# First two tiles in groups of 256 features, x's squares added on VectorE, output weights' squares on ScalarE

**Profiler page.** One profiled execution on the slowest core, in us unless ns is written; L12 is line 12 of the kernel. 1 busy time (PEld: TensorE's weight loads), 2 busy tenths in 40 slices (PEclk: granted clock), 3 DMA queues, 4 the chain that ended last, 5 costly groups with the idle time before them and its releaser, 6 DMA issues.

```text
span 626.6 us, 9345 instructions; the slowest of 8 cores (623.0 to 626.6 us)
## 1 busy us (share of the span) xinstructions
PE 598.2 (95%) x2832; PEld 271.9 (43%) x2832; DVE 432.5 (69%) x689; ACT 196.9 (31%) x368; POOL 370.9 (59%) x337
## 2 busy tenths in 40 slices
PE   3799999999998999999999999999999999999995
PEld 1244444455543444444444444444444444444442
DVE  1275923466889887777777778777777859785775
ACT  0244424456672222322322332232230014400243
POOL 9201999400001156999999999999813596523950
PEclk9999999999998999999999999999999999999998
DMA  8999361555410011133234224133431929883433
GB/s 100 161 168 256 113 219 41 192 196 189 165 51 0 2 67 69 35 127 135 72 114 161 75 86 159 49 112 134 159 138 48 319 104 310 314 283 114 189 134 135
DMA packets 28209, 86.07 MB, mean 137 GB/s; under 512 B 2432, under 2 KB 9600, under 8 KB 24832
## 3 DMA queue, kind: packets, MB, share of 16 engines
q1 hardware_dynamic: 19568, 54.27, 25.0%
q0 software_dynamic: 8448, 30.94, 19.1%
q10 hardware_dynamic: 144, 0.26, 0.1%
HBM read 60.82 MB, written 23.59 MB: 135 GB/s over the span
## 4 chain that ended last, share of the span: by engine, by line
PE 79%; DVE 6%; issue 4%; ACT 4%; DMA 4%; POOL 1%; DVEq 0%; ACTq 0%; POOLq 0%
PE P L560 44%; PE P L851 23%; PE P L295 6%; PE P L327 4%; DMA xf<-xfm 4%; DVE z L460 3%; ACT junk L430 2%; PE P L259 1%; ACT lnst L431 1%; POOL xf L80 1%; POOL proj L80 1%; PE P L360 1%; PE P L442 1%; DVE xsum L186 1%; ACT lnst L433 0%
## 5 line engine op out<-in xcount | busy, mean ns | idle before, releaser
L560 PE MATMUL P<-x1t,ring 128*128 128x512 bf16 x768 | 182.9, 380 | 4.5 <-DVE ebuf L579 3.0
L186 POOL TENSOR_TENSOR ring<-ring 128x512 bf16<-128x512 bf16 x120 | 135.2, 1160 | 13.3 <-DMA ring<-wgu 9.5
L560 PE MATMUL P<-xsum,ring 128*128 128x512 bf16 x576 | 141.0, 381 | 0.3 <-DVE xsum L186 0.3
L560 PEld LDWEIGHTS P<-x1t,ring 128*128 128x128 bf16 x768 | 74.9, 98 | 96.3 <-issue 7.8
L621 POOL TENSOR_TENSOR hact<-wbuf,hact 128x512 bf16<-128x512 f32 x24 | 27.8, 1160 | 124.7 <-ACT ebuf L575 76.4
L186 POOL TENSOR_TENSOR stage<-stage 128x512 bf16<-128x512 bf16 x60 | 70.8, 1215 | 43.8 <-DMA stage<-wd 41.9
L560 PEld LDWEIGHTS P<-xsum,ring 128*128 128x128 bf16 x576 | 56.5, 98 | 69.1 <-issue 2.5
L851 PE MATMUL P<-tbuf,hact 128*128 128x512 bf16 x384 | 83.7, 379 | 0.0
L295 PE MATMUL P<-xf,proj 128*128 128x512 bf16 x256 | 60.1, 394 | 14.5 <-DMA proj<-projT 13.1
L851 PE MATMUL P<-tbuf,sbuf 128*128 128x512 bf16 x288 | 62.8, 379 | 0.0
L575 ACT ACTIVATE ebuf<-P 128x512 f32<-128x512 f32 x48 | 28.2, 588 | 102.1 <-PE P L560 102.1
(11 more groups left out here) (83 smaller groups left out, 668.3 us busy)
## 6 DMA issues: line engine op xcount, KB each, us to landing
tbuf<-t_hbm SPq DMA_DIRECT2D x14, 1536.0 KB, 7.8
ring<-wgu POOLq DMA_DIRECT2D x12, 1024.0 KB, 5.3
xtok_sb<-xtok SPq DMA_DIRECT2D x16, 512.0 KB, 3.6
t_hbm<-stage SPq DMA_DIRECT2D x8, 896.0 KB, 5.0
stage<-wd POOLq DMA_DIRECT2D x12, 512.0 KB, 3.7
xf<-xfm POOLq DMA_DIRECT2D x16, 256.0 KB, 25.7
x_hbm<-x1k SPq DMA_DIRECT2D x16, 256.0 KB, 2.0
xres<-x_hbm SPq DMA_DIRECT2D x16, 256.0 KB, 6.6
```

The costliest lines, as they stand in the source:

```text
L186: out[o] = (p.mark(eng, lambda e: e.tensor_tensor(d, a, b, op), *toks, *behind),)
L560: fn = lambda e, dk=dk, lhsT=lhsT, rhs=rhs: e.matmul(bank(b), lhsT, rhs, start=(start and dk == 0), stop=(stop and dk == 3), skip_group_ch ...
```

**Timings so far.**

| what | value |
|---|---|
| median time | 631.14 us |
| profiled execution: time, span of its slowest core | 628.51 us, 626.6 us |
| TensorE (PE) busy | 598.2 us, 95% |
| VectorE (DVE) busy | 432.5 us, 69% |
| ScalarE (ACT) busy | 196.9 us, 31% |
| GpSimd (POOL) busy | 370.9 us, 59% |
| TensorE's share of the chain that ended last | 79% |
| first feature product starts | 9.60 us |
| first attention product starts | 113.66 us |

**Reference program.**

```python
def _rfs(xw, ab, AB, gs):
    dot_products = jnp.einsum('...d,rd->...r', xw, ab[:, None] * gs)
    correction = (0.5 * jnp.sum(xw * xw, axis=-1))[..., None] * (ab * ab)
    return 1.0 / math.sqrt(NUM_RFS) * AB * jnp.exp(dot_products - correction)
weights = _rfs(input_weights, xis, jnp.exp(xis), proj_matrix)   # 1024 outputs x 1024 features
feats = _rfs(x, xis, jnp.exp(xis), proj_matrix)                 # 16384 tokens x 1024 features
attn = jnp.einsum('bsr,or->bso', feats, weights)
x = _layernorm(x + attn, axis=-1)
h = jax.nn.silu(x @ wg.T) * (x @ wu.T)                          # int8-range weights, hidden 3072
x = _layernorm(x + h @ wd.T, axis=-1)
```

**Patch.** The second half of the projection matrix is loaded in two parts of 256 features each, with the second tile of x between them, and the products of tiles 0 and 1 follow in units of four or two feature blocks (`feat_part`). The squares of x are folded on VectorE from 4,096 to 1,024 columns before the norm's products. The squares of the output weights are taken by ScalarE, and the weights' norm stands in the middle of its unit. One small exponential is issued at the start.

```diff
@@ -146,6 +146,7 @@
 
     t_xis = p.dma("sync", "ld_xis", xisc[:, :], xisc_h[:, :])
     t_src = p.mark("vector", lambda e: e.memset(identsrc[:, :], 1.0))
+    t_zero = p.mark("vector", lambda e: e.memset(lnst[:, 0:8], 0.0))
     t_half = p.mark("vector", lambda e: e.memset(mhalf[:, :], -0.5))
     t_bias = p.mark("vector", lambda e: e.tensor_scalar_add(biasx[:, :], xisc[:, :], -LN32), t_xis)
 
@@ -158,6 +159,9 @@
     def load_x(t, k):
         o = t * 4096 + k * 1024
         ld_x[t, k] = load(f"ld_x{t}{k}", xf[:, o:o + 1024], xfm_h[:, o:o + 1024])
+
+    p.mark("scalar", lambda e: e.activation(lnst[:, 8:16], lnst[:, 0:8], AF.Exp), t_zero)
+
 
     def load_pj(g, k):
         o = g * 4096 + k * 1024
@@ -168,8 +172,22 @@
         load_pj(0, k)
     t_ident = p.mark("gpsimd", lambda e: e.affine_select(
         ident[:, :], identsrc[:, :], [[-1, 128]], OP.is_equal, 0.0, base=0, channel_multiplier=1), t_src)
+    for k in range(2):
+        load_pj(1, k)
     for k in range(4):
+        load_x(1, k)
+    for k in range(2, 4):
         load_pj(1, k)
+
+    def pj(rc, dk):
+
+        if rc < 4:
+            o = dk * 512 + rc * 128
+            return proj[:, o:o + 128], ld_pj[0, dk // 2]
+        h = rc // 2 - 2
+        o = 4096 + h * 2048 + dk * 256 + (rc % 2) * 128
+        return proj[:, o:o + 128], ld_pj[1, 2 * h + dk // 4]
+
     def sums(view, toks, plan):
 
 
@@ -209,7 +227,7 @@
         st_stage[s] = p.dma("gpsimd" if s < 4 else "sync", f"st_stage{s if s < 4 else 4}", t_hbm[:, :, s * 512:(s + 1) * 512],
                             stage[b][:, :].rearrange("p (k n) -> p k n", k=7), *stage_done[s])
 
-    for t in (1, 2, 3):
+    for t in (2, 3):
         for k in range(4):
             load_x(t, k)
     for k in range(4):
@@ -246,22 +264,25 @@
     t_sq = {}
 
     def norm_x(t):
+
         o = (t % 2) * 4096
+        half = []
         for k in range(2):
             a, b = k * 2048, (k + 1) * 2048
-            t_sq[t, k] = p.mark("vector", lambda e, a=a, b=b: e.tensor_tensor(
+            t_q = p.mark("vector", lambda e, a=a, b=b: e.tensor_tensor(
                 sqx[:, o + a:o + b], xf[:, t * 4096 + a:t * 4096 + b], xf[:, t * 4096 + a:t * 4096 + b], OP.mult),
                 ld_x[t, 2 * k], ld_x[t, 2 * k + 1], sq_read.get(t - 2))
+            half.append(p.mark("vector", lambda e, c=o + a: e.tensor_tensor(
+                sqx[:, c:c + 1024], sqx[:, c:c + 1024], sqx[:, c + 1024:c + 2048], OP.add), t_q))
+        t_sq[t] = p.mark("vector", lambda e: e.tensor_tensor(
+            sqx[:, o:o + 1024], sqx[:, o:o + 1024], sqx[:, o + 2048:o + 3072], OP.add), *half)
 
     def norm_x_mm(t, b):
         o = (t % 2) * 4096
-        for dk in range(DK):
-            fn = lambda e, dk=dk: e.matmul(
-                bank(b), mhalf[:, :], sqx[:, o + dk * 512:o + (dk + 1) * 512], start=(dk == 0), stop=(dk == DK - 1))
-            if dk < DK - 1:
-                p.run("tensor", fn, t_sq[t, dk // 4], t_half, freed[b])
-            else:
-                sq_read[t] = p.mark("tensor", fn)
+        p.run("tensor", lambda e: e.matmul(bank(b), mhalf[:, :], sqx[:, o:o + 512], start=True, stop=False),
+              t_sq[t], t_half, freed[b])
+        sq_read[t] = p.mark("tensor", lambda e: e.matmul(
+            bank(b), mhalf[:, :], sqx[:, o + 512:o + 1024], start=False, stop=True))
         c = (t % 2) * 512
         s_ready[t] = p.mark("scalar", lambda e: e.activation(
             sbc[:, c:c + 512], bank(b), AF.Copy), sq_read[t], sbc_used.get(t - 2))
@@ -269,8 +290,7 @@
 
     def norm_w(k):
         a, b = k * 2048, (k + 1) * 2048
-        t_sq["w", k] = p.mark("vector", lambda e: e.tensor_tensor(
-            sqw[:, a:b], iw[:, a:b], iw[:, a:b], OP.mult), ld_iw[k])
+        t_sq["w", k] = p.mark("scalar", lambda e: e.activation(sqw[:, a:b], iw[:, a:b], AF.Square), ld_iw[k])
 
 
     unit = [0]
@@ -289,40 +309,42 @@
         arg_used[s] = t_out
         return t_arg, t_out
 
-    def feat_mm(rc, dk, t, b, g):
-        lhsT = proj[:, g * 4096 + dk * 512 + (rc % 4) * 128:g * 4096 + dk * 512 + (rc % 4) * 128 + 128]
+    def feat_mm(rc, dk, t, b):
+        lhsT, t_pj = pj(rc, dk)
         rhs = xf[:, t * 4096 + dk * 512:t * 4096 + (dk + 1) * 512]
         fn = lambda e: e.matmul(bank(b), lhsT, rhs, start=(dk == 0), stop=(dk == DK - 1))
-        w = (ld_x[t, dk // 2], ld_pj[g, dk // 2], freed[b] if dk == 0 else None)
+        w = (ld_x[t, dk // 2], t_pj, freed[b] if dk == 0 else None)
         if dk == DK - 1:
             return p.mark("tensor", fn, *w)
         p.run("tensor", fn, *w)
         return None
 
+    def feat_part(t, rcs, banks, mid=None, at=6):
+        toks = {}
+        for dk in range(DK):
+            if dk == at and mid is not None:
+                mid((banks[0] + 7) % 8)
+            for rc, b in zip(rcs, banks):
+                toks[rc] = feat_mm(rc, dk, t, b)
+        return t, rcs, banks, toks
+
     def feat_unit(t, g, mid=None):
         b0 = 4 * (unit[0] % 2)
         unit[0] += 1
-        toks = {}
-        for dk in range(DK):
-            if dk == 6 and mid is not None:
-                mid((b0 + 7) % 8)
-            for j in range(4):
-                toks[j] = feat_mm(4 * g + j, dk, t, b0 + j, g)
-        return b0, toks
-
-    def feat_evict(t, g, b0, toks):
-        for j in range(4):
-            rc = 4 * g + j
+        return feat_part(t, range(4 * g, 4 * g + 4), range(b0, b0 + 4), mid)
+
+    def feat_evict(t, rcs, banks, toks):
+        for rc, b in zip(rcs, banks):
             o = (t % 2) * 512
-            freed[b0 + j], t_exp[t, rc] = evict_exp(
-                bank(b0 + j), sbc[:, o:o + 512], s_ready[t], rc, 512,
-                fe[:, t * 4096 + rc * 512:t * 4096 + (rc + 1) * 512], toks[j])
-            sbc_used[t] = freed[b0 + j]
+            freed[b], t_exp[t, rc] = evict_exp(
+                bank(b), sbc[:, o:o + 512], s_ready[t], rc, 512,
+                fe[:, t * 4096 + rc * 512:t * 4096 + (rc + 1) * 512], toks[rc])
+            sbc_used[t] = freed[b]
 
     t_wexp = {}
 
     def w_mm(rc, dk, oh, b):
-        lhsT = proj[:, (rc // 4) * 4096 + dk * 512 + (rc % 4) * 128:(rc // 4) * 4096 + dk * 512 + (rc % 4) * 128 + 128]
+        lhsT, _ = pj(rc, dk)
         rhs = iw[:, dk * 1024 + oh * 512:dk * 1024 + (oh + 1) * 512]
         fn = lambda e: e.matmul(bank(b), lhsT, rhs, start=(dk == 0), stop=(dk == DK - 1))
         w = (ld_iw[dk // 2], freed[b] if dk == 0 else None)
@@ -336,11 +358,11 @@
         unit[0] += 1
         toks = {}
         for dk in range(DK):
+            if dk == 4 and mid is not None:
+                mid((b0 + 4) % 8 + 2)
             for j in range(2):
                 for oh in range(2):
                     toks[j] = w_mm(2 * n + j, dk, oh, b0 + 2 * j + oh)
-        if mid is not None:
-            mid((b0 + 4) % 8 + 2)
         return b0, toks
 
     sw_ready = [None]
@@ -369,31 +391,34 @@
 
 
     norm_x(0)
-    u = feat_unit(0, 0)
+    u = feat_part(0, range(4), range(4))
     norm_x_mm(0, 7)
-    feat_evict(0, 0, *u)
+    feat_evict(*u)
+    u = feat_part(0, (4, 5), (4, 5))
+    feat_evict(*u)
     norm_x(1)
-    u = feat_unit(0, 1)
-    feat_evict(0, 1, *u)
-
-    u = feat_unit(1, 0, mid=lambda b: norm_x_mm(1, b))
+    u = feat_part(1, range(4), (6, 7, 0, 1))
+    v = feat_part(1, (4, 5), (2, 3), mid=lambda b: norm_x_mm(1, 4), at=4)
+    feat_evict(*u)
+    u = feat_part(0, (6, 7), (4, 5))
+    feat_evict(*v)
+    feat_evict(*u)
+    v = feat_part(1, (6, 7), (6, 7))
     norm_x(2)
-    feat_evict(1, 0, *u)
-    u = feat_unit(1, 1)
+    feat_evict(*v)
+
+    u = feat_unit(2, 0, mid=lambda b: norm_x_mm(2, b))
     norm_x(3)
-    feat_evict(1, 1, *u)
-
-    u = feat_unit(2, 0, mid=lambda b: norm_x_mm(2, b))
-    feat_evict(2, 0, *u)
+    feat_evict(*u)
     norm_w(0)
     norm_w(1)
     u = feat_unit(2, 1)
-    feat_evict(2, 1, *u)
+    feat_evict(*u)
     norm_w(2)
     norm_w(3)
 
     u = feat_unit(3, 0, mid=lambda b: norm_x_mm(3, b))
-    feat_evict(3, 0, *u)
+    feat_evict(*u)
     for n in range(4):
         u = w_unit(n, mid=norm_w_mm if n == 0 else None)
         if n == 0:
@@ -411,7 +436,7 @@
         stage_sums(s)
         stage_store(s)
     u = feat_unit(3, 1)
-    feat_evict(3, 1, *u)
+    feat_evict(*u)
     t_mm1 = ("s_tensor", p.count["s_tensor"])
@@ -941,8 +966,9 @@ 
-    projT = np.ascontiguousarray(
-        proj.T.reshape(DK, 128, 2, 512).transpose(1, 2, 0, 3).reshape(128, 8192))
+    pT = proj.T.reshape(DK, 128, 1024).transpose(1, 0, 2)
+    projT = np.concatenate([pT[:, :, a:b].reshape(128, -1) for a, b in ((0, 512), (512, 768), (768, 1024))], axis=1)
+    projT = np.ascontiguousarray(projT)
```

**Forecast.** TensorE was taken to set the pace in the first 113 us once the first loads are in. Removals of 7.5 us less a new wait of 3 us leave 4.5 us: 631.1 to 626.5 us, range 623.0 to 629.5.

**Outcome.** Change in run time: -0.64%.

The changed kernel took 626.62 us (median of 6 runs, 625.24 to 627.96), the kernel before, in six runs, 630.55 us (629.68 to 631.99): a ratio of 0.9936, 95% interval 0.9915 to 0.9956. That is 3.9 us less, and 0.1 us beside the forecast of 626.5 us. The profile shows that the forecast's terms alone did not make this sum.

A forecast was written before the change was run, and what follows sets the result against it.

The forecast's parts named there:

- 24 fewer products, 5.2 us: On TensorE, each of x's four squared-norm sums shrinks from eight products to two, saving 5.2 us.
- Two waits removed, 2.3 us: On TensorE, the waits for the first norm's copy, 1.47 us, and the weights' norm, 0.83 us, go.
- The second tile just fits: Loads of x: the second tile's last piece lands by 31.69 us, TensorE reaching it at about 32.7 us.
- A new wait of 3 us, from squares in ScalarE's queue: Output-weight squares delay the fourth norm's copy and evictions; TensorE, at 70.2 us, waits about 3 us for two banks.
- find room: On VectorE, the three adds per tile were said to fit in; no cost was counted.
- TensorE's pace of 0.216 us, taken as given: After the first feature unit's weights arrive, TensorE runs almost without a gap, 64 products in 13.98 us.

The follow-up runs named there:

- the first experiment: The changed kernel with the fold of x's squares undone, no adds on VectorE and eight products per norm again: 627.96 us, ratio 0.9956.

**Why the prediction was right, and by which terms it was not.**

The forecast took 7.5 us of products and waits off TensorE, added a new wait of 3 us, and came to 626.5 us; 626.6 us was measured. The changed stage below runs from the first product after the last wait for projection weights to the first attention product.

The main cause of the measured gain is work and waits taken off TensorE: 24 norm products of 0.216 us, 5.2 us, and two waits of 1.47 and 0.83 us. What was given back is a lower clock in the measurement that was forecast, and at full clock, where the kernel was measured again, a new wait. With the three adds per tile left out, which keeps all the removals and has no new wait of this size, the changed stage took 84.0 us in the mean of the cores instead of 91.5: 7.5 us less, as forecast for the removals.

*24 fewer products, 5.2 us.* Right in size: two forms of the changed kernel without the adds, one with eight products per norm and one with two, took 50.07 and 44.89 us, each on core 0 at full clock, on two chips, from the stage's first product to the first of the weights. But the fold does not bring it by itself. Put alone into the kernel before, it took the kernel from 630.5 to 628.4 us only: the adds push the evictions back on VectorE, and on a core at full clock TensorE waits 2.9 and 1.2 us for banks. In the new order of units those banks are free in time, but for about 0.3 us at the fourth norm (with the adds the 64 products ahead of it took 14.12 us, without them 13.81). With the fold alone undone, the changed kernel took 628.0 us against 630.5 for the kernel before, at full clock.

*Two waits removed, 2.3 us.* Right: the timeline has neither, and the change without its fold shortens the stage by 2.7 us in the mean of the cores. The wait of 1.47 us held the load of ScalarE's function table, 1.28 us, which now runs before the first product. A wait costs a little more than its row says: a single product's row is 0.38 us long at a pace of 0.216 us, so each row of idle time leaves out about 0.16 us.

*The second tile just fits.* The forecast had its last piece land about when TensorE needs it. Right: no product of x waits for x.

*A new wait of 3 us, from squares in ScalarE's queue.* The mechanism was right and the size too large. At full clock the wait was 2.02 us: the fourth norm's copy starts at 67.16 us, when the squares end, while TensorE has been at the weights since 65.05 us. It sits at another place than forecast: three products into the first unit of weights, at the bank that still holds the fourth norm. Where it was forecast, at the weights' norm and for two banks of the evictions, two cores waited 0.35 us. And its length hangs on VectorE's adds, of which the forecast said that they "find room": with them left out the wait was gone, the changed stage took 83.8 instead of 86.2 us on most cores, and the kernel 623.1 against 624.5 us. The squares back on VectorE were not tried.

*TensorE's pace of 0.216 us, taken as given.* This is the step that failed in the measurement that was forecast: 64 products that took 13.98 us took 15.41 and 16.67 us. The 4.4 us that the lower clock cost from 28 to 72 us, by an estimate from granted clocks of 0.93 and 0.87 on the two dies, stood in no term, and they took the place of the wait, which slower products hid almost wholly. That 626.5 us met 626.6 us is therefore partly luck: at full clock the changed kernel took 624.5 us, 5.7 us less than the kernel before beside it, where 4.6 us had been forecast.

Why the clock fell there stays open. In the later profiles, on two chips, no form of the kernel lost it on a whole die in this stage: not the changed kernel itself, not with six constant products more per norm, not with six data products more. In the first measurement, whose chip is not recorded, the changed kernel lost it in all six timed executions (mean clock of the second die's cores 0.984 to 0.989 over the span, against 0.990 and more in the later runs), while the kernel before took 629.7 to 632.0 us. So the program alone does not bring the loss about, and by its times the kernel before did not have it. Whether the chip, the time or something in the program that acts only there brought it was not tried. The forms with more products, the one with the fold undone and the one with the fold alone ran on a chip on which the changed kernel itself never ran, so they cannot decide it.

The Trainium skill, "TensorE: Matmul & The Clock Gate", section "Seeing it yourself", describes a peak-current limit that holds a whole die at 13/16 of its clock, 0.81. The trace agrees in the level and in that whole dies go together: from 60 to 66 us all four cores of the second die stood at 0.81. It does not agree with the page's advice to budget that clock for dense work on all cores: the kernel before ran on eight cores at a mean of 0.993 or more.

**What to carry to other kernels.**

Price a change of one engine's work by what stands behind it in every queue: three adds of 0.69 us on VectorE moved evictions, squares and a copy, and ended as 2.0 us on TensorE. A fold that shortens TensorE's work needs an order of units in which the banks are free earlier too; alone, on a core at full clock, it gave back four fifths. And when a forecast fits, compare term by term, and measure the unchanged kernel again, beside the first experiment, before explaining a clock.

**What the runs showed of the hardware.**

The granted clock of one program can differ between measurements: the changed kernel ran from 28 to 72 us at 0.93 and 0.87 on the two dies in the first and at 1.00 on both dies in the second, 626.6 against 624.5 us, each steady over its executions.

A short wait can cost more than itself. In the second measurement of the changed kernel core 6 waited 2.71 us for weights, and later 2.02 us for the copy, as every core did. Its timeline of TensorE:

```profile
21.98 3.36 PE L315 MATMUL P<-xf,proj 128*128 128x512 bf16 x8 [2.71 <-DMA proj<-projT]
...
71.49 4.47 PE L349 MATMUL P<-iw,proj 128*128 128x512 bf16 x13 [2.02 <-ACT sbc L287]
```

Eight products took 3.36 us instead of 1.89, and thirteen took 4.47 us instead of the 2.97 of core 0: for a while after each wait the clock was at the lower of its two levels, 1.2 instead of 2.4 GHz (mean granted clock 0.80 from 18 to 24 us and 0.72 from 72 to 78 us). The seven other cores kept the higher one after the same wait of 2.02 us. Core 6's stretch was 89.12 us instead of 86.25, and it was the slowest core.
